# Attention with 32 rows for each head and constants made on the chip, score matmuls not alternating

## Chip, cores and metric

One Trainium2 chip; the kernel runs on its 8 cores, each with two of the sixteen batches and no exchange between them. The metric is the device time in microseconds of the slowest core.

## What is computed

Two transformer-like layers on x of 16 x 256 x 128, in fp32: layer norm and attention a (causal, no bias), layer norm and feed-forward, layer norm and attention b (not causal, with gamma, beta and biases), and the same feed-forward again, each added to x. Both attentions have 16 heads of 8 numbers:

```
q, k, v = split(layernorm(x) @ W_qkv)              # 16 heads of 8
att = softmax(q @ k.T / sqrt(8))                   # a: causal; b: all keys, minus the row's maximum
x = x + (att @ v) @ W_out
tf = sigmoid(gelu(gelu(gelu(h@w1+b1)@w2+b2)@w3+b3)@w4+b4); h = h + coupling(tf) * twist(h)    # three times
```

## The kernel before

A core holds two batches of 256 tokens. An attention is worked in 8 units (`UNITS`), one for each batch and group of four heads: phase p = 0 is attention a (`causal`), p = 1 is b. The instruction order of every engine is written out by hand in `run`: `unit(p, u)` on each engine issues the work of unit u with parts of the following ones mixed in, and `first_unit`, `second_unit`, `first_maxima` and `last_units` are the special orders at the ends. `busy(bank, n)` puts n filler matmuls on zeros into TensorE's queue. Engines meet by semaphores that count.

For fp32 accuracy at one pass, q and k are split into a high part (rounded) and a low part. `make_qk` multiplies x by weights in three matmuls each for k and q, into 96 rows (`SL`): three copies of a group's 32 rows. ScalarE copies the high parts (`high_parts`), VectorE replaces one copy by the low part (`low_parts`). So one matmul with 96 rows of contraction gives all cross terms of a group. To pick one head, k is multiplied by a mask of rows for each of the four heads, into `km` (`mask_k_dve`, `mask_k_act`, `mask_k_pool`), split among three engines.

Each row's maximum is found first: `scores_for_max` computes scores in pieces of up to 512 columns (three pieces a unit in a, where a bf16 matmul adds the causal mask, four in b), VectorE reduces them (`maxima`), `spread_maxima` writes them negated into `mw`, `turn_max` transposes them on TensorE and ScalarE copies them (`max_row`) into rows 96 to 127 of q. Against these stand rows of ones in `km`, written once by `max_rows`. `scores` then has 128 rows of contraction, two matmuls a head, and gives scores minus maximum, transposed. ScalarE takes `exponentials`, in a GpSimd zeroes what lies above the diagonal (`keep_causal_pool`), and `times_v` multiplies by v in 16 matmul records in four column groups. Identity, masks and signs come from DRAM in `const`.

PSUM has 8 banks: three for the pieces (`MX`), two for the scores (`ST`), one for q and k (`GEN`), one for the output (`O`) and one for transposes (`TAIL`).

Of the kernel before, what the change touches and what calls it, by code (L numbers as in the profile page):

```python
# [28 lines left out]
SL = 3 * GW  # L29
# [10 lines left out]
CONST = dict(ident=P, causal_qk=P, cap=P, head_rows=HG, signs=1)  # L40
WEIGHTS_A = dict(wq=D, wk=D, wv=D, wo=D)
WEIGHTS_B = dict(wq=D, wk=D, wv=D, wo=D, bqk=2 * G, bv=D, bproj=D, gamma=1, beta=1)
WEIGHTS_F = dict(w1=D, w1t=D, w2=D // 2, w3=D // 2, w4=2 * P, g1=D // 2, g2=D // 4, g3=P, cb1=1, cb2=1, cb3=1, cb4=1,
# [24 lines left out]
def slots(v):  # L68

    return v.rearrange("p (g r) -> p g r", r=GW).unsqueeze(2).broadcast_to([P, G, 3, GW])  # L70


def in_slots(w):
    return w.rearrange("p g (s r) -> p g s r", s=3)
# [7 lines left out]
def allocate(nc, ctx):  # L82
# [4 lines left out]
    for name, layout in (("const", CONST), ("wa", WEIGHTS_A), ("wb", WEIGHTS_B), ("wf", WEIGHTS_F)):  # L87
        S[name + "_in"] = sb(name + "_in", [P, width(layout)])
        S[name] = views(S[name + "_in"], layout)
    for name, shape, dt in (  # L90
            ("X", [P, NT, D], F32), ("N", [P, NT, D], F32), ("ident_h", [P, P], BF16), ("causal_h", [P, HG, P], BF16), ("zeros_h", [P, 2 * T], BF16),
            ("max_row", [P, HG], F32), ("minus_half", [P, 2], F32), ("ar3", [P, 1], F32), ("ar7", [P, 1], F32), ("cb4", [P, 1], F32), ("gb3", [P, 1], F32),
            ("tiny", [P, 1], F32),
            ("wqkha", [P, 2, G, SL], F32R), ("wqkla", [P, 2, G, SL], F32R),
            ("wqkhb", [P, 2, G, SL], F32R), ("wqklb", [P, 2, G, SL], F32R),

            ("stats", [P, LNS, 2, 6], F32), ("mv", [P, LNS, 2, 2], F32), ("veps", [P, LNS, 2], F32), ("rstd", [P, LNS, 2], F32),

            ("km", [P, G, HG, T], F32R), ("vx", [P, NB, 2, 2 * HG * VB], F32), ("mw", [P, 2, 2, P - SL], F32),
            ("xn", [P, NB, 2, D], F32), ("xnT", [P, NB, T], F32), ("xh", [P, NB, T], F32R), ("xl", [P, NB, T], F32R),  # L100
            ("qk", [P, G, 2, T], F32R), ("rmax", [P, 2, 2, HG], F32), ("probs", [P, 2, HG, 2 * T], F32),
# [15 lines left out]
    for name in (  # L117

            "const_in_sem", "wa_in_sem", "wb_in_sem", "wf_in_sem", "x0_in_sem", "x1_in_sem", "stored",

            "pool_step",
            "busy_ready", "zeroed", "max_rowed", "km_rows", "high_a", "low_a", "high_b", "low_b", "consts_h", "f_ready", "wv_ones",

            "ln_sums", "ln_moments", "vepsr", "rsq",

            "lnr", "xt", "xhr", "xlr", "xtr",

            "vg", "vxr", "osb", "ot", "yn", "yt", "ytc", "pj", "res", "normed", "biased",

            "gen", "hi", "lo", "kmr", "kmr2",  # L130

            "mr", "mt", "mrow", "kept", "kept2", "pv",

            "mx", "red", "st", "ex", "rec_step"):
        sem(name)
# [3 lines left out]
def load_and_prepare(nc, S, x, const, wa, wb, wf):  # L139
# [4 lines left out]
    def load():  # L144
        sp = nc.sync
        sp.dma_start(S["X"][:, 0:2, :], tiles[:, 0:2, :]).then_inc(S["x0_in_sem"], 16)
        sp.dma_start(S["wa_in"][:], wa).then_inc(S["wa_in_sem"], 16)
        sp.dma_start(S["const_in"][:], const).then_inc(S["const_in_sem"], 16)
        sp.dma_start(S["X"][:, 2:4, :], tiles[:, 2:4, :]).then_inc(S["x1_in_sem"], 16)
        sp.dma_start(S["wf_in"][:], wf).then_inc(S["wf_in_sem"], 16)  # L150
        sp.dma_start(S["wb_in"][:], wb).then_inc(S["wb_in_sem"], 16)

    def clear():
# [4 lines left out]
        q.memset(S["max_row"][:], 0.0).then_inc(S["zeroed"], 1)  # L158
        pool.wait_ge(S["zeroed"], 1)
        q.affine_select(out=S["max_row"][:], in_=S["max_row"][:], compare_op=ALU.not_equal, fill=1.0,  # L160
                        base=-SL, pattern=[[-DH, HG]], channel_multiplier=1).then_inc(S["max_rowed"], 1)
        q.memset(S["mw"][:], 0.0)
        q.memset(S["vx"][:], 0.0).then_inc(S["zeroed"], 1)
        pool.wait_ge(S["zeroed"], 2)
# [4 lines left out]

    def max_rows(engine, groups):  # L170
        engine.wait_ge(S["max_rowed"], 1)
        for g in groups:
            dst, src = S["km"][SL:P, g, :, :], S["max_row"][SL:P, :].unsqueeze(2).broadcast_to([P - SL, HG, T])
            if engine is nc.scalar:
                last = nc.scalar.activation(dst, src, ACT.Identity)
            else:
                last = engine.tensor_copy(dst, src)
        last.then_inc(S["km_rows"], 1)
# [22 lines left out]
    def masks():  # L201

        dve = nc.vector
        dve.wait_ge(S["const_in_sem"], 16)
        dve.tensor_copy(S["ident_h"][:], S["const"]["ident"])
        dve.tensor_copy(S["causal_h"][:], S["const"]["causal_qk"].unsqueeze(1).broadcast_to([P, HG, P])).then_inc(S["consts_h"], 1)

    def feed_forward_weights():
        q = nc.gpsimd
        q.wait_ge(S["wf_in_sem"], 16)  # L210
        q.wait_ge(S["const_in_sem"], 16)
        f = S["wf"]

        q.tensor_scalar(f["w1t"], f["w1t"], S["const"]["signs"], None, ALU.mult)
# [11 lines left out]
    step.load, step.clear, step.max_rows = load, clear, max_rows  # L226
    step.high_parts, step.high_parts_dve, step.low_parts = high_parts, high_parts_dve, low_parts
    step.masks, step.feed_forward_weights = masks, feed_forward_weights
# [42 lines left out]
def attention_steps(nc, S):  # L271
# [6 lines left out]
    ident, ps, X = S["const"]["ident"], S["ps"], S["X"]  # L278
    km, vx, mw, xn, xnT, xh, xl, qk, rmax, probs, os_, rec, y, yT = (S[n] for n in (
        "km", "vx", "mw", "xn", "xnT", "xh", "xl", "qk", "rmax", "probs", "os", "rec", "y", "yT"))  # L280
# [3 lines left out]
    TR = GEN  # L284
# [7 lines left out]

    def pool_heads(B):

        return 2 if causal(B) else 3

    def turn_x(B, bank=TAIL):
        pe = nc.tensor  # L300
        pe.wait_ge(S["lnr"], B + 1)
        if B == 0:
            pe.wait_ge(S["const_in_sem"], 16)
# [6 lines left out]
    def make_v(B):  # L310
        pe = nc.tensor
        pe.wait_ge(S["xtr"], B + 1)
        for t in range(2):
# [4 lines left out]
    def make_qk(B, g, banks=(GEN, GEN)):  # L318
# [3 lines left out]
        if g == 0:  # L322
            pe.wait_ge(S["xhr"], B + 1)
            if b == 0:
                pe.wait_ge(S["high_" + phase(B)], 1)
                pe.wait_ge(S["low_" + phase(B)], 2)
        if banks[0] is GEN:
            wait(pe, S["lo"], 2 * u)
        for n in (1, 0):
            part = banks[n][0:SL, n * T:(n + 1) * T]  # L330
# [6 lines left out]
    def pieces(B):  # L337

        if causal(B):
            return [(0, slice(0, HG), P), (1, slice(0, 2), T), (1, slice(2, HG), T)]  # L340
        return [(t, slice(n, n + 2), T) for n in (0, 2) for t in range(2)]

    def piece_number(B, g, j):
        u, of_a = G * B + g, 3 * UNITS
        return 3 * u + j if causal(B) else of_a + 4 * (u - UNITS) + j

    step.piece_count = lambda B: len(pieces(B))

    def scores_for_max(B, g, j):
        pe, u, n = nc.tensor, G * B + g, piece_number(B, g, j)  # L350
        t, heads, keys = pieces(B)[j]
        if j == 0:
            pe.wait_ge(S["lo"], 2 * u + 2)
            pe.wait_ge(S["kmr"], u + 1)
        if heads.stop == HG:
            pe.wait_ge(S["kmr2"], u + 1)
        if n == 0:
            pe.wait_ge(S["consts_h"], 1)
        wait(pe, S["red"], n - 2)
        cols = (heads.stop - heads.start) * keys  # L360
        m = MX[n % 3][:, 0:cols]
        last = pe.matmul(m, qk[0:SL, g, 0, t * P:(t + 1) * P], km[0:SL, g, heads, 0:keys], start=True, stop=True)  # L362
        if causal(B):

            on_diagonal = m.rearrange("p (i k) -> p i k", k=keys)[:, :, t * P:(t + 1) * P]
            last = pe.matmul(on_diagonal, S["ident_h"][:], S["causal_h"][:, heads, :], start=False, stop=True,  # L366
                             skip_group_check=True)
        last.then_inc(S["mx"], 1)

    def turn_max(B, g):  # L370
        pe, u = nc.tensor, G * B + g
        pe.wait_ge(S["mr"], u + 1)
        wait(pe, S["mrow"], u)
        for t in range(2):
            last = pe.matmul(TR[SL:P, t * P:(t + 1) * P], mw[:, u % 2, t, :], ident, start=True, stop=True)  # L375
        last.then_inc(S["mt"], 1)

    def scores(B, g, i):
        pe, u = nc.tensor, G * B + g
        h = HG * u + i  # L380
        if i == 0:
            pe.wait_ge(S["mrow"], u + 1)
        if h == 0:
            pe.wait_ge(S["km_rows"], 2)
        if i == 1 and u % UNITS == 0:
            pe.wait_ge(S["lo"], 2 * u + 4)
        wait(pe, S["ex"], h - 1)
        s, q = ST[i % 2], qk[:, g, 0, :]
        if causal(B):
            pe.matmul(s[:, T:3 * P], km[:, g, i, P:T], q[:, P:T], start=True, stop=True)  # L390
            last = pe.matmul(s[:, 0:T], km[:, g, i, 0:P], q, start=False, stop=True, skip_group_check=True)  # L391
        else:
            for c in range(2):
                last = pe.matmul(s[:, c * T:(c + 1) * T], km[:, g, i, c * P:(c + 1) * P], q, start=True, stop=True)  # L394
        last.then_inc(S["st"], 1)

    def times_v(B, g):

        pe, u, b = nc.tensor, G * B + g, B % NB
        if g == 0:  # L400
            wait(pe, S["osb"], B)
            pe.wait_ge(S["vxr"], B + 1)
        if causal(B):
            pe.wait_ge(S["kept"], u + 1)
# [1283 lines left out]
```

## Time and profile before

| | |
|---|---|
| times of three runs | 163.31, 163.13, 162.49 us |
| median | 163.13 us |
| span of the profiled execution, slowest core | 160.7 us |
| spans of its eight cores | 159.2 to 160.7 us |
| TensorE, VectorE, ScalarE, GpSimd busy | 89%, 73%, 57%, 40% of the span |
| first score matmul of attention a, of attention b | 19.06 us, 91.64 us |

The span runs from the first to the last instruction of the core; a timed run also holds what lies around it, 2.4 us between the median and this span. Filler matmuls count as busy.

### The profile page before, as it was taken

The page shows a single profiled execution, that of the slowest core. Times are in us where ns is not written, and L with a number is a line of the kernel's source. Part 1 is how long each engine was busy: PE and PEld are TensorE (multiplying, and loading weights), DVE is VectorE, ACT ScalarE, POOL GpSimd, SP SyncE. Part 2 cuts the span into 40 slices and gives each one's busy share as a digit, 9 for nine tenths or more (in the row PEclk, how much of TensorE's full clock was granted, in tenths as well). Part 3 has the DMA queues.
Part 4 walks back from the last instruction along what each step waited for, and adds up shares of the span by engine and source line. Part 5 has one row for each costly group of instructions (what it writes and reads, how often), then busy time and mean ns, then how long its engine had stood idle before and what let it go on. Part 6 is the DMA issues. An engine that isn't in the chain of part 4 may idle for free.

```text
span 160.7 us, 2797 instructions; the slowest of 8 cores (159.2 to 160.7 us)
## 1 busy us (share of the span) xinstructions
PE 142.6 (89%) x959; PEld 88.0 (55%) x959; DVE 116.7 (73%) x304; ACT 92.2 (57%) x221; POOL 65.0 (40%) x115
## 2 busy tenths in 40 slices
PE   6589997999999989999949995999999898989880
PEld 2156666677666654464436483687776545446230
DVE  5784967648855549788996979787996606875992
ACT  8244296768866753361543483887885693445330
POOL 7412046495535751303862433042370220189600
PEclk9977999999999996999996599999999999999999
DMA  6710000000000000000000000000000000000011
GB/s 106 235 49 0 0 0 4 2 0 8 0 0 0 4 0 0 0 4 0 0 2 0 0 0 0 4 0 0 6 0 0 0 4 0 2 0 4 2 30 33
DMA packets 1678, 2.01 MB, mean 13 GB/s; under 512 B 128, under 2 KB 1280, under 8 KB 1664
## 3 DMA queue, kind: packets, MB, share of 16 engines
q1 hardware_dynamic: 1664, 1.83, 4.5%
q8 instruction: 8, 0.13, 0.4%
q14 instruction: 6, 0.05, 0.1%
HBM read 1.57 MB, written 0.26 MB: 11 GB/s over the span
## 4 chain that ended last, share of the span: by engine, by line
PE 64%; DVE 17%; ACT 9%; issue 4%; DMA 3%; POOL 1%; SPq 1%; DVEq 0%
PE ps L223 9%; PE ps L362 8%; PE ps L413 7%; PE ps L394 6%; PE ps L375 5%; DVE rmax L570 4%; DMA const_in<-const 3%; PE ps L737 3%; ACT probs L495 2%; PE ps L391 2%; PE ps L767 2%; PE ps L335 2%; PE ps L331 2%; PE ps L332 2%; PE ps L390 2%
## 5 line engine op out<-in xcount | busy, mean ns | idle before, releaser
L570 DVE TENSOR_REDUCE rmax<-ps 128x2 f32<-128x512 f32 (+1 forms) x56 | 36.6, 687 | 10.4 <-PE ps L366 5.1
L495 ACT ACTIVATE probs<-ps 128x384 f32<-128x384 f32 (+1 forms) x64 | 33.3, 542 | 14.6 <-PE ps L391 7.5
L223 PE MATMUL ps<-zeros_h 128*128 128x512 bf16 x103 | 34.1, 440 | 1.4 <-POOL zeros_h L156 1.4
L647 POOL TENSOR_TENSOR km<-qk,const_in 96x512 fp32r<-96x512 f32 (+1 forms) x13 | 16.0, 1234 | 35.1 <-DVE qk L551 18.2
L362 PE MATMUL ps<-km,qk 96*128 96x512 f32 x56 | 23.3, 469 | 1.7 <-DVE qk L551 1.5
L257 POOL TENSOR_TENSOR rstd<-veps,minus_half 128x2 f32<-128x2 f32 x8 | 5.8, 722 | 35.2 <-DVE veps L252 35.1
L413 PE MATMUL ps<-probs,vx 128*32 128x256 f32 (+1 forms) x256 | 17.8, 358 | 0.0
L223 PEld LDWEIGHTS ps<-zeros_h 128*128 128x128 bf16 x103 | 9.4, 111 | 10.4 <-issue 5.9
L394 PE MATMUL ps<-qk,km 128*128 128x256 f32 x64 | 13.8, 313 | 0.7 <-ACT probs L495 0.7
L656 POOL TENSOR_SCALAR_AFFINE_SELECT probs<-probs 128x256 f32<-128x256 f32 x30 | 11.4, 406 | 6.5 <-ACT probs L495 6.4
L394 PEld LDWEIGHTS ps<-qk,km 128*128 128x128 f32 x64 | 10.3, 192 | 6.0 <-ACT probs L495 2.3
L362 PEld LDWEIGHTS ps<-km,qk 96*128 96x128 f32 x56 | 10.3, 197 | 4.3 <-DVE qk L551 1.9
L815 ACT ACTIVATE h<-ps,wf_in 128x256 f32<-128x256 f32 x12 | 5.5, 471 | 12.3 <-PE ps L744 10.6
L375 PE MATMUL ps<-const_in,mw 128*32 128x128 f32 x64 | 10.4, 288 | 1.8 <-DVE mw L578 1.8
L479 ACT ACTIVATE km<-qk,const_in 96x256 fp32r<-96x256 f32 x24 | 11.3, 503 | 0.8 <-DVE qk L549 0.6
L390 PE MATMUL ps<-qk,km 128*128 128x128 f32 x32 | 9.7, 302 | 1.5 <-ACT probs L495 1.5
L413 PEld LDWEIGHTS ps<-probs,vx 128*32 128x32 f32 x256 | 8.4, 109 | 4.3 <-issue 0.7
L391 PE MATMUL ps<-qk,km 128*128 128x256 f32 x32 | 10.0, 333 | 0.0
L549 DVE TENSOR_TENSOR qk<-ps,qk 32x256 fp32r<-32x256 f32 x16 | 6.7, 420 | 4.3 <-ACT qk L465 2.0
L486 ACT ACTIVATE qk<-ps 32x256 fp32r<-32x256 f32 x16 | 6.0, 377 | 6.2 <-PE ps L375 5.7
L551 DVE SCALAR_TENSOR_TENSOR qk<-ps,wb_in,qk 32x256 fp32r<-32x256 f32 x16 | 7.7, 478 | 1.7 <-ACT qk L467 1.3
L375 PEld LDWEIGHTS ps<-const_in,mw 128*32 128x32 f32 x64 | 5.9, 112 | 4.9 <-DVE mw L578 2.3
(147 smaller groups left out, 282.8 us busy)
## 6 DMA issues: line engine op xcount, KB each, us to landing
wf_in<-weights_f SPq DMA_DIRECT2D x1, 436.0 KB, 6.3
wb_in<-weights_b SPq DMA_DIRECT2D x1, 389.0 KB, 6.8
X<-x_in SPq DMA_DIRECT2D x2, 128.0 KB, 3.9
wa_in<-weights_a SPq DMA_DIRECT2D x1, 256.0 KB, 4.6
y_out<-X SPq DMA_DIRECT2D x2, 128.0 KB, 1.9
const_in<-const SPq DMA_DIRECT2D x1, 194.5 KB, 4.7
```

Of the source, the lines that this page charges most:

```text
L223: nc.tensor.matmul(S["ps"][0:rows, bank, :], S["zeros_h"][:, 0:rows], S["zeros_h"][:], start=True, stop=True)
L362: last = pe.matmul(m, qk[0:SL, g, 0, t * P:(t + 1) * P], km[0:SL, g, heads, 0:keys], start=True, stop=True)
L375: last = pe.matmul(TR[SL:P, t * P:(t + 1) * P], mw[:, u % 2, t, :], ident, start=True, stop=True)
L390: pe.matmul(s[:, T:3 * P], km[:, g, i, P:T], q[:, P:T], start=True, stop=True)
L391: last = pe.matmul(s[:, 0:T], km[:, g, i, 0:P], q, start=False, stop=True, skip_group_check=True)
L394: last = pe.matmul(s[:, c * T:(c + 1) * T], km[:, g, i, c * P:(c + 1) * P], q, start=True, stop=True)
L413: last = pe.matmul(O[32 * i:32 * i + 32, n * T + skip:(n + 1) * T], vx[:, b, c, col:col + 32], probs[:, u % 2, i, c * T:(c + 1) * T - skip ...
L479: last = act.activation(km[0:SL, g, i, :], qk[0:SL, g, 1, :].bitcast(F32), ACT.Copy, scale=S["const"]["head_rows"][0:SL, i:i + 1])
L495: act.activation(probs[:, u % 2, i, 0:cols], ST[i % 2][:, 0:cols], ACT.Exp, scale=scale).then_inc(S["ex"], 1)
L570: dve.reduce_max(rmax[:, u % 2, t, heads], MX[n % 3][:, 0:cols].rearrange("p (i k) -> p i k", k=keys), AX).then_inc(S["red"], 1)
L647: pool.tensor_tensor(km[0:SL, g, 0:n, :], qk[0:SL, g, 1, :].bitcast(F32).unsqueeze(1).broadcast_to([SL, n, T]), S["const"]["head_rows"][0: ...
L656: last = pool.affine_select(out=w, in_=w, compare_op=ALU.is_ge, fill=0.0, base=0, pattern=[[0, 2], [1, P]], channel_multiplier=-1)
```

## The change

A head now has 32 rows of its own: three slots (`SLOTS`) of 8 for the high and low parts and one slot whose first row (`ROW`) holds the ones and the maximum. A group's four heads fill 128 rows. `scores` and the pieces of the maxima contract over 32 rows (`rows(i)`), one head at a time, and `km` with its masks is gone. A piece is now one head (four a unit in both attentions, 384 columns in a). A score matmul pair and a piece's pair form a beat: first the head's two, then the piece's two, then in a the mask. `high_parts` writes only a masked rounding (`hm`) and `low_parts` subtracts it over all rows; in b, from the third unit on, ScalarE copies q and k out and GpSimd splits them (`split_qk_pool`). `turn_max` adds q by an identity matmul and the maxima by two more, in one pass each, on 128 rows, and `max_row` copies all rows into `qm`. In b the reduction negates and writes `mw` itself. `make_qk` runs three units ahead; `times_v` is split in halves. `const` is no longer loaded: identity, causal mask and cap are made on GpSimd, signs travel with the feed-forward weights, `weights_a` is loaded in two parts, the second one behind the second half of x.

```diff
-SL = 3 * GW
+SLOTS, SW = 3, 4 * DH
+ROW = SLOTS * DH
...
-        sp.dma_start(S["wa_in"][:], wa).then_inc(S["wa_in_sem"], 16)
-        sp.dma_start(S["const_in"][:], const).then_inc(S["const_in_sem"], 16)
+        sp.dma_start(S["wa_in"][:, 0:FIRST_A], wa[:, 0:FIRST_A]).then_inc(S["wa_in_sem"], 16)
         sp.dma_start(S["X"][:, 2:4, :], tiles[:, 2:4, :]).then_inc(S["x1_in_sem"], 16)
+        sp.dma_start(S["wa_in"][:, FIRST_A:], wa[:, FIRST_A:]).then_inc(S["wav_in_sem"], 16)
...
+        q.affine_select(out=S["ident"][:], in_=S["ident"][:], compare_op=ALU.is_equal, fill=0.0,
+                        base=0, pattern=[[-1, P]], channel_multiplier=1).then_inc(S["ident_made"], 1)
...
+    def split_by_pool(u):
+        return u >= UNITS + 2
...
-        last = pe.matmul(m, qk[0:SL, g, 0, t * P:(t + 1) * P], km[0:SL, g, heads, 0:keys], start=True, stop=True)
+    def max_half(B, g, i, t):
+        part, keys = piece_part(B, g, i, t)
+        last = nc.tensor.matmul(part, qk[rows(i), g, 0, t * P:(t + 1) * P], keys, start=(t == 0), stop=True, skip_group_check=True)
...
+    def mask_max(B, g, i):
...
+        pe.matmul(on_diagonal, S["ident_h"][:], S["causal_h"][:], start=False, stop=True, skip_group_check=True).then_inc(S["mx"], 1)
...
+    def score_half(B, g, i, c):
+        s, k, q = ST[i % 2], qk[rows(i), g, 1, c * P:(c + 1) * P], qm[rows(i), (G * B + g) % 2, :]
...
+    def scores_beside_max(B, g, i, B2, g2, j):
+        before_scores(B, g, i)
+        before_max(B2, g2, j, j == 0)
+        for half in range(2):
+            score_half(B, g, i, half)
+        for half in range(2):
+            max_half(B2, g2, j, half)
+        if causal(B2):
+            mask_max(B2, g2, j)
...
+    def turn_max(B, g):
+        pe.matmul(row[:, 0:T], S["ident_r"][:], qk[:, g, 0, :], start=True, stop=True)
...
+        for t in range(2):
+            last = pe.matmul(row[:, t * P:(t + 1) * P], mw[:, u % 2, t, :], S["ident_r"][:], start=False, stop=True, skip_group_check=True)
...
+    def split_qk_pool(B, g):
...
+        for n in (1, 0):
+            pool.wait_ge(S[("full_q", "full_k")[n]], n_th + 1)
+            pool.tensor_scalar(hp[:, u % 2, n, :], full[:, u % 2, n, :], S["wa"]["low_rows"][:, n:n + 1], S["wa"]["ones_a"][:, n:n + 1],
+                               ALU.mult, ALU.add).then_inc(S["hp_made"], 1)
...
+        pool.tensor_tensor(qk[:, g, :, :], full[:, u % 2], hp[:, u % 2].bitcast(F32), ALU.subtract).then_inc(S["lo_pool"], 1)
...
         def unit(p, u):
+            beat(B, g, 0, n1, 2)
+            if u == 0 and p == 0:
+                att.turn_x(B + 1)
+            if n3:
+                att.make_qk(*n3)
             if u == 5:
                 att.turn_o(B - 1)
+            beat(B, g, 1, n1, 3)
+            if back:
+                att.times_v(*back, (0,))
+            beat(B, g, 2, n2, 0)
...
+            if back:
+                att.times_v(*back, (1,))
             if n1:
                 att.turn_max(*n1)
+            if u == 2:
+                att.make_v(B + 1)
+            beat(B, g, 3, n2, 1)
```

`beat` calls `scores_beside_max`, or `scores` alone where no piece is left. n1, n2 and n3 are the units one, two and three ahead, `back` the one before.

## Rows read from the trace of the kernel before

**Rows 1.** The page's busy times: us, share of the span, instructions.

```profile
PE 142.6 (89%) x959; PEld 88.0 (55%) x959; DVE 116.7 (73%) x304; ACT 92.2 (57%) x221; POOL 65.0 (40%) x115
```

**Rows 2.** Windows in steady attention a and b: start:end, length, busy us by engine, PEclk, DMA.

```profile
28.00:55.00 27.00, 26.04 (x241) 17.84 (x232) 17.42 (x41) 19.95 (x47) 15.64 (x36) 1.00 0.00 2
103.00:117.00 14.00, 14.00 (x123) 10.28 (x126) 11.26 (x24) 11.59 (x26) 4.39 (x3) 1.00 0.01 2
```

**Rows 3.** Timeline of TensorE, one unit of b: start us, length us, instruction.

```profile
109.35 0.50 PE L394 MATMUL ps<-qk,km 128*128 128x256 f32 x2
109.69 0.28 PE L331 MATMUL ps<-xh,wqkhb 128*96 128x256 f32 x1
...
110.40 0.63 PE L362 MATMUL ps<-km,qk 96*128 96x512 f32 x2
110.87 0.65 PE L394 MATMUL ps<-qk,km 128*128 128x256 f32 x4
111.35 0.72 PE L362 MATMUL ps<-km,qk 96*128 96x512 f32 x2
...
112.40 0.30 PE L375 MATMUL ps<-const_in,mw 128*32 128x128 f32 x1
...
113.82 0.50 PE L394 MATMUL ps<-qk,km 128*128 128x256 f32 x2
```

**Rows 4.** Timeline, first score matmul of units 0, 4, 5 and 7 of a.

```profile
19.06 0.31 PE L390 MATMUL ps<-qk,km 128*128 128x128 f32 x1
...
38.63 0.33 PE L390 MATMUL ps<-qk,km 128*128 128x128 f32 x1
...
42.85 0.33 PE L390 MATMUL ps<-qk,km 128*128 128x128 f32 x1
...
52.35 0.33 PE L390 MATMUL ps<-qk,km 128*128 128x128 f32 x1
```

**Rows 5.** Timeline of TensorE in b: starts of units 0, 1, 7; times_v alone.

```profile
91.64 0.71 PE L394 MATMUL ps<-qk,km 128*128 128x256 f32 x1
...
100.04 0.71 PE L394 MATMUL ps<-qk,km 128*128 128x256 f32 x3
...
126.92 1.07 PE L413 MATMUL ps<-probs,vx 128*32 128x256 f32 x16
127.92 0.74 PE L394 MATMUL ps<-qk,km 128*128 128x256 f32 x4
```

**Rows 6.** Timeline of the start: VectorE's first mask copy, TensorE's first piece.

```profile
6.51 0.23 DVE L205 CAST ident_h<-const_in 128x128 bf16<-128x128 f32 x1 [1.00 <-DMA const_in<-const]
...
14.55 0.47 PE L362 MATMUL ps<-km,qk 96*128 96x512 f32 x1
```

**Rows 7.** Timeline at the entry to attention b: TensorE's first piece.

```profile
84.74 0.50 PE L362 MATMUL ps<-km,qk 96*128 96x512 f32 x1 [1.45 <-DVE qk L551]
```

**Rows 8.** Timeline of TensorE: a filler and the next instruction of another tile.

```profile
71.21 0.39 PE L223 MATMUL ps<-zeros_h 128*128 128x512 bf16 x1
71.53 0.60 PE L781 MATMUL ps<-wf_in,h 64*128 64x2 f32 x4
```

**Rows 9.** Groups by line and shape: count, busy us, mean ns, idle before and releaser.

```profile
L570 DVE TENSOR_REDUCE rmax<-ps 128x2 f32<-128x512 f32 x48 | 31.6, 686 | 8.6 <-PE ps L362 4.5 <-PE ps L366 3.5
...
L495 ACT ACTIVATE probs<-ps 128x512 f32<-128x512 f32 x32 | 18.3, 596 | 7.0 <-PE ps L394 6.5
L413 PE MATMUL ps<-probs,vx 128*32 128x256 f32 x192 | 16.1, 386 | 0.0
...
L551 DVE SCALAR_TENSOR_TENSOR qk<-ps,wb_in,qk 32x256 fp32r<-32x256 f32 x16 | 7.7, 478 | 1.7 <-ACT qk L467 1.3
L647 POOL TENSOR_TENSOR km<-qk,const_in 96x512 fp32r<-96x512 f32 x7 | 7.3, 1037 | 16.9 <-DVE qk L549 16.9
...
L467 ACT ACTIVATE qk<-ps,wb_in 96x256 fp32r<-96x256 f32 x16 | 6.6, 464 | 1.5 <-PE ps L335 1.1
...
L970 POOL TENSOR_TENSOR tN<-tN,ct 128x256 f32<-128x256 f32 x2 | 1.4, 724 | 0.2
```

More of the change, by code:

```diff
@@ L335, in make_qk, with piece_part @@
             pe.matmul(part, wh[:, n, g, :], xl[:, b, :], start=False, stop=True).then_inc(S["gen"], 1)
-    def pieces(B):
+    def piece_part(B, g, i, t):
+        u = G * B + g
         if causal(B):
[L340 to L361, printed above, removed]
-        last = pe.matmul(m, qk[0:SL, g, 0, t * P:(t + 1) * P], km[0:SL, g, heads, 0:keys], start=True, stop=True)
-        if causal(B):
[L365 to L368, printed above, removed]
+            return piece_bank(u, i)[:, t * P:P + t * T], qk[rows(i), g, 1, 0:P + t * P]
@@ new lines, in before_scores @@
+    def before_scores(B, g, i):
+        pe, u = nc.tensor, G * B + g
+        if i == 0:
+            pe.wait_ge(S["mrow"], u + 1)
+        wait(pe, S["ex"], HG * u + i - 1)
+    def score_half(B, g, i, c):
+        s, k, q = ST[i % 2], qk[rows(i), g, 1, c * P:(c + 1) * P], qm[rows(i), (G * B + g) % 2, :]
+        if causal(B) and c == 1:
+            part, q = s[:, T:3 * P], q[:, P:T]
+        else:
+            part = s[:, c * T:(c + 1) * T]
+        last = nc.tensor.matmul(part, k, q, start=(c == 0), stop=True, skip_group_check=True)
+        if c == 1:
+            last.then_inc(S["st"], 1)
@@ L373, in turn_max @@
-        wait(pe, S["mrow"], u)
+        row = row_bank(u)
+        wait_row_bank(pe, u)
+        pe.matmul(row[:, 0:T], S["ident_r"][:], qk[:, g, 0, :], start=True, stop=True)
+        if causal(B):
+            pe.wait_ge(S["mr"], u + 1)
+        else:
+            pe.wait_ge(S["red"], HG * (u + 1))
         for t in range(2):
-            last = pe.matmul(TR[SL:P, t * P:(t + 1) * P], mw[:, u % 2, t, :], ident, start=True, stop=True)
+            last = pe.matmul(row[:, t * P:(t + 1) * P], mw[:, u % 2, t, :], S["ident_r"][:], start=False, stop=True, skip_group_check=True)
@@ L376, in turn_max @@
         last.then_inc(S["mt"], 1)
[L378 to L395, printed above, removed]
@@ L408, in times_v @@
         w, n = g % 2, g // 2
-        for c in range(2):
+        for c in chunks:
             for i in range(HG):
@@ L1048, in _, with beat @@
         busy = pre.keep_busy
-        def unit(p, u):
-            ff = ffs[p]
-            (B, g), n1, n2, back = (ahead(p, u, n) for n in (0, 1, 2, -1))
-            b, pieces = B % NB, att.piece_count(B)
-            att.scores(B, g, 0)
-            if u == 0:
-                busy(6, 2)
-            att.scores(B, g, 1)
-            if u == 2:
-                att.scores_for_max(*n1, pieces - 1)
+        def beat(B, g, i, beside, j):
+            if beside:
+                att.scores_beside_max(B, g, i, *beside, j)
+            else:
+                att.scores(B, g, i)
```

688 lines of the change are left out of this document (305 added, 383 removed).

## The prediction, made before the changed kernel ran

> **What bounds the kernel now.** I read the busy shares first, then the stages, then the order of instructions on TensorE in one steady unit of each attention, then what separates one instruction from the next there. TensorE is busy for 89% of the span, though a good part of that is filler matmuls on zeros [rows 1]. In the steady stretches of attention a and b nothing else comes near it: it is busy for 26.04 of 27 us and for 14.00 of 14.00, with ScalarE at 74% and 83%, VectorE at 65% and 80% [rows 2]. So a steady unit is as long as TensorE's queue. In b it repeats every 4.47 us (109.35 to 113.82), and the reader can add it up: first head's scores 0.34, q and k 0.71, two 512-column pieces 0.47, four score matmuls 0.48, then 1.05 for two more pieces and the last head (with a wait on the maxima), then 1.42 for turn_max, times_v and what follows them [rows 3]. In a it repeats every 4.22 us (38.63 to 42.85) [rows 4]. The first two units of b are unlike that: 8.4 us from 91.64 to 100.04 for the first alone [rows 5]. Two other stretches are not TensorE's: the start, where the first piece of the maxima is issued at 14.55 [rows 6], and the entry to attention b, where TensorE waited 1.45 us for VectorE [rows 7].
>
> **What one matmul and one change of tile cost.** Six q/k matmuls of 256 columns take 0.71, so 0.12 each, and four score matmuls 0.48, also 0.12 [rows 3]. A matmul here costs 0.12 whether it has 96 or 128 rows of contraction, so I price one with 32 rows the same. A single 512-column filler takes 0.32 up to the next instruction when that one uses another tile of the array (71.21 to 71.53), while 512 columns in one tile shape take 0.235 [rows 3, 8]. Leaving one tile shape for another therefore costs about 0.1. Weights cannot be loaded ahead over the change: two score matmuls take 0.34 just after a change against 0.24 otherwise [rows 3]. So a change costs 0.2 ahead of 128 columns of fp32 weights, and 0.1 ahead of narrow or bf16 ones. times_v, alone, takes 1.00 with its change, so 0.90 [rows 5].
>
> **The change on TensorE, a steady unit of b.** Added are 8 one-head matmuls for the maxima, beside 8 for the scores, in four beats. In a beat the head's two share one group of 32 rows and the piece's two another. If the second score matmul runs beside the first of the piece, a beat takes 3 x 0.12 = 0.35; if nothing does, 4 x 0.12 = 0.47. The trace has no two neighbouring matmuls in different row groups. The nearest are times_v's 16 records in 0.90 at 0.386 each, which do run side by side in different column groups [rows 5, 9]. I take 0.35. The sum is beats 1.40, q and k 0.71, times_v 0.90, and turn_max as three one-pass matmuls 0.36 (four two-pass ones before). Then come the changes of tile: times_v is split in two and every beat is a 32-row tile, so there are seven (beat 0 to q/k, to beat 1, to times_v, to beat 2, to times_v, to turn_max, to beat 3), five at 0.2 and two at 0.1, 1.2. The next unit also waits for max_row behind beat 3, about 0.15. Together 4.7 against 4.47: +0.25 a unit.
>
> **A steady unit of a.** Beats 1.40, four masks of 256 columns 0.44, q and k 0.71, times_v 0.68 (its second half works on half the columns), turn_max 0.36. The mask matmul uses all 128 rows, so each beat is entered and left by a change: eleven, five at 0.2 and six at 0.1, 1.6. Together 5.2 against 4.22: +1.0 a unit. The bound from below on both is that a 32-row tile drains for free; a then comes to about 3.9 and b to 3.7.
>
> The Trainium skill ("TensorEngine Tiling (Array Packing)", Key Properties) says that changing the tiling mode, not just the tile, drains TensorE. The 0.1 above agrees [rows 8]; by a version of the kernel without that rule a unit of a would be 1.6 shorter.
>
> **The other engines** don't take over. ScalarE in b: 4 x 0.596, two copies at 0.464, and max_row, now on 128 rows, at most 0.464 [rows 9]: 3.8. The km masks are gone. VectorE in b: 4 x 0.686 = 2.7, no low_parts. In a its pieces are 384 wide, between 0.478 (256 wide) and 0.686 (512) [rows 9], say 0.58: 2.3 plus spread and low_parts, 3.3. GpSimd loses km (1.04 a unit in a) and in b gets the split: two operations of 256 elements and one of 512, for which 0.724 and 1.037 are the nearest [rows 9]; 2.5 to 3.6, I take 2.9. It fits into 4.7, but not for the first one: the split of unit 2 starts only after root of batch 1 and holds up beat 2 of unit 0 by about 1.4.
>
> **The stages that are not steady.** At the start the load of const is gone; VectorE waited 1.00 for it [rows 6] and then copied two masks, ahead of the normalised x. It also splits x before it takes up the second batch's sums, and no km is built on VectorE and ScalarE ahead of the first piece. By these I put the first piece at 12.0 in place of 14.55; the fourth piece is one more than the three of before, but the first score matmul waits for less behind turn_max: 15.9 in place of 19.06, -3.2. Clearing of more tiles on GpSimd lies under the loads of x and weights and costs nothing; were it to outlast them, root and the normalised x would be late by as much. At the entry to b VectorE's three km masks go, which stand in its queue ahead of the low_parts that TensorE waited 1.45 for [rows 7]; of the fillers ahead of turn_max one goes, and turn_max is fed sooner. First score matmul of b 2.5 earlier.
>
> **The sum**, up to the start of the last unit of each attention, against the profiled span of 160.7:
> - start: -3.2
> - a, before 19.06 to 52.35 = 33.3 [rows 4]. After: 4.6 for unit 0 (no times_v), 5.2 for 1, 3 and 4, 5.8 for 2 and 5 (v, and the output of batch 0), 3.6 for 6: 35.4, so +2.1; the last unit +0.2
> - entry to b: -2.5
> - b, before 91.64 to 127.92 = 36.3 [rows 5]. After: 5.0 for unit 0 (its stall included), 4.7 for 1, 3 and 4, 5.2 for 2, 5.3 for 5, 3.7 for 6: 33.3, so -3.0; the last unit +0.2
> - waits between engines that a hand-made order of this kind brings, judged by units 0 to 3 of a, which took 4.9 each (19.06 to 38.63) where the steady one takes 4.22 [rows 4], of which I take a fifth, 0.15, for each of 14 units: +2.0
>
> Sum -4.2: a span of 156.5. The median of the runs shown, 163.1, is 2.4 above the span, so 159.0.
>
> **Rivals.**
> - *The row groups run one after the other.* 26 beats with a piece in each attention, 52 in all, at 0.12 more: +6.2, 165.2. It ends on the other side and does so as soon as more than two thirds of the hoped-for overlap is missing (4.2 of 6.2). For it: a matmul of 256 columns and its load of weights both take about 0.12, so loading one after another would be enough to cause it. Against it: the column groups of times_v overlap [rows 9].
>
> The Trainium skill ("TensorE: Matmul & The Clock Gate", Part 3: Packing small matmuls) says that a load of weights overlaps with matmuls in flight only where the row group differs, and that matmuls keep their order. That speaks for one overlap in a beat, 0.35, and against two; no row here shows it.
>
> - *Changes of tile are nearly free for 32-row tiles*, or hidden where TensorE waits anyway. Half the price of the nine more changes in a and five more in b gives back 0.6 x 7 + 0.45 x 7 = 7.3: 152. For it: all prices come from 64-row or narrow tiles and from a matmul or two. Against it: the drain is seen at each of those.
> - *GpSimd's split sets the pace of b.* At 3.6 and behind add_bias and root it would be late by half a microsecond in six units and by 2.1 in the first: +3.5, 162.5, no change worth the name. For it: its chain is copy, two operations, one more. Against it: the result is needed a whole unit later.
> - *The gain at the start and at the entry to b doesn't come* because TensorE's fillers and the second batch's norm hold the first units: +3 to +5, 162 to 164.
>
> **Chances.** 159.0 (156 to 162) 0.35; cheap changes 0.22; serial row groups 0.20; GpSimd 0.11; no gain at the ends 0.12. About 0.5% (0.8 us) is what a measurement of this kernel can tell from no change. Faster takes the first two, and a part of the fourth and fifth: 0.60. Same takes most of the fourth and a part of the fifth: 0.12. Slower takes the serial case and the rest: 0.28. The range of 152.0 to 165.5 reaches to both bounds.
>
> **What the profile after would show.** First score matmul near 16; a steady unit of a near 5.2 and of b near 4.7, with a gap of some 0.2 before each beat and each mask; the first matmul of a piece starting within 0.02 of a head's second one (0.12 later if serial); attention b's first score matmul some 4 us earlier; GpSimd's three operations in b at 2.9 together. A steady unit of a under 4.3 would prove the price of the changes wrong, and with it the forecast.

## The result, and the profile after

The changed kernel takes 200.56 us (median of 6 runs, 199.11 to 202.07), the kernel before beside it 163.19 (6 runs, 162.49 to 163.31). The ratio is 1.2345, 95% interval 1.2285 to 1.2405: 23% slower, where 159.0 was forecast and 165.5 was the range's upper end. (Ratios here are over those runs alone in which the two dies of four cores ran alike, for the changed kernel 200.58 and 202.07; by the medians it is 1.229.) The prediction was wrong.

The page of the changed kernel, its slowest core, number 5: busy times, then TensorE's busy share and the clock that it was granted, in 40 slices of the span. The first line answers to [rows 1].

```profile
span 197.4 us, 2871 instructions; the slowest of 8 cores (173.5 to 197.4 us)
...
PE 182.4 (92%) x1010; PEld 107.7 (55%) x1010; DVE 105.3 (53%) x275; ACT 84.8 (43%) x201; POOL 65.4 (33%) x127
...
PE   7888899999999999889977999999998999989891
...
PEclk9999755555555555999998555555555555999998
```

The same line of the page of the kernel before:

```profile
PEclk9977999999999996999996599999999999999999
```

VectorE and ScalarE have less to do than before, GpSimd about as much. TensorE is busy 40 us longer, and its clock line says why: for more than half of the span (23 of 40 slices), in the body of each attention, it was granted half the clock, 1.2 GHz in place of 2.4. It is not short of work there; the busy digits above those fives are nines but for one eight. The windows of [rows 2], in the changed kernel (core 5), and one more inside attention b (columns as there):

```profile
28.00:55.00 27.00, 27.00 (x151) 16.89 (x151) 10.65 (x21) 11.13 (x24) 6.42 (x19) 0.50 0.01 2
103.00:117.00 14.00, 12.81 (x59) 8.56 (x57) 8.54 (x20) 6.11 (x14) 6.43 (x11) 0.65 0.00 1
125.00:140.00 15.00, 15.00 (x89) 9.50 (x87) 5.75 (x10) 6.84 (x14) 4.97 (x7) 0.50 0.00 1
```

Before, the granted clock was 1.00 in both of its windows [rows 2]. The cores of one execution differ; a core's span goes mostly with its clock:

```profile
core 0: 173.5 us, clock 0.858
...
core 5: 197.4 us, clock 0.693
```

In the six timed executions every core of the changed kernel had a mean clock between 0.689 and 0.875 (48 values), while in the 288 values of the kernel before that were taken beside the experiments none was under 0.945. The metric is the slowest core's, so it gets a core with one of the lowest clocks.

The fall itself, on core 5, by windows (columns as above) and then in TensorE's timeline:

```profile
20.00:21.00 1.00, 0.98 (x7) 0.59 (x7) 1.00 (x3) 1.00 (x4) 0.13 (x1) 1.00 0.06 16
21.00:22.00 1.00, 0.29 (x3) 0.32 (x4) 1.00 (x3) 0.23 (x1) 0.70 (x2) 0.88 0.00 0
22.00:23.00 1.00, 1.00 (x7) 0.78 (x6) 0.17 (x2) 0.49 (x1) 0.07 (x1) 0.50 0.00 0
```

```profile
20.70 0.28 PE L417 MATMUL ps<-causal_h,ident_h 128*128 128x256 bf16 x1
21.71 0.51 PE L443 MATMUL ps<-qm,qk 32*128 32x256 f32 x1 [0.73 <-DVE rmax L655]
...
22.48 0.56 PE L384 MATMUL ps<-xh,wqkha 128*128 128x256 f32 x1
22.84 0.41 PE L385 MATMUL ps<-xh,wqkla 128*128 128x256 f32 x1
23.05 0.41 PE L388 MATMUL ps<-xl,wqkha 128*128 128x256 f32 x1
```

After a wait of 0.73 us for VectorE, the q/k matmuls behind it follow each other at 0.21 us, where 0.12 is the full rate [rows 3]; that pace is how the half clock looks in a timeline. On this core the clock came back only at the feed-forward, in spite of 27.00 us busy of 27.

It doesn't have to be so. Core 0 fell at the same place of the program, behind the same wait (24.8 us), came back at about 28 us, within attention a, and then did the same work at the full clock:

```profile
30.00:45.00 15.00, 15.00 (x144) 9.82 (x145) 9.14 (x21) 9.47 (x22) 6.00 (x17) 1.00 0.01 3
```

At the end of a it fell again (0.51 from 57 to 63 us) and once more in b (0.50 from 103 to 114). So the same instructions, with TensorE busy all the time, run at either level for many microseconds; what the runs below compare is how often and for how long a version is at the lower one.

**The same units at both levels.** One unit of a, by its first turn_max matmul, on core 0 (clock 1.00 there) and then on core 5 (0.50):

```profile
29.79 0.38 PE L468 MATMUL ps<-qk,ident_r 128*128 128x256 f32 x1
30.01 0.33 PE L474 MATMUL ps<-ident_r,mw 128*128 128x128 f32 x2
30.27 0.38 PE L443 MATMUL ps<-qm,qk 32*128 32x256 f32 x1
30.28 0.49 PE L406 MATMUL ps<-qk 32*128 32x128 f32 x2
30.50 0.21 PE L443 MATMUL ps<-qm,qk 32*128 32x128 f32 x1
30.70 0.28 PE L417 MATMUL ps<-causal_h,ident_h 128*128 128x256 bf16 x1
30.92 0.38 PE L443 MATMUL ps<-qm,qk 32*128 32x256 f32 x1
...
34.48 0.39 PE L468 MATMUL ps<-qk,ident_r 128*128 128x256 f32 x1
```

```profile
27.74 0.58 PE L468 MATMUL ps<-qk,ident_r 128*128 128x256 f32 x1
...
35.67 0.58 PE L468 MATMUL ps<-qk,ident_r 128*128 128x256 f32 x1
```

4.69 us at the full clock, 7.93 at half. In b the unit is 4.37 (core 0, 119.51 to 123.88), and 7.2 to 7.6 on core 5.

### The profile page after: what moved, and what is told of

It is laid out like the page before. It is cut to its first block, busy times and chain, and to the rows that moved or that the text cites. A ratio compares the mean times of both kernels' runs of the same rounds, so it can differ in the third digit from the quotient of the medians.

```text
span 197.4 us, 2871 instructions; the slowest of 8 cores (173.5 to 197.4 us)
## 1 busy us (share of the span) xinstructions
PE 182.4 (92%) x1010; PEld 107.7 (55%) x1010; DVE 105.3 (53%) x275; ACT 84.8 (43%) x201; POOL 65.4 (33%) x127
## 4 chain that ended last, share of the span: by engine, by line
PE 73%; DVE 12%; ACT 6%; issue 4%; DMA 2%; POOL 1%; SPq 0%; DVEq 0%; ACTq 0%
PE ps L443 15%; PE ps L494 14%; PE ps L417 5%; PE ps L406 4%; PE ps L384 4%; PE ps L231 4%; PE ps L468 3%; PE ps L388 3%; PE ps L385 3%; PE ps L840 3%; PE ps L474 2%; PE ps L833 2%; DMA wa_in<-weights_a 2%; PE ps L508 2%; PE ps L870 2%
## 5 line engine op out<-in xcount | busy, mean ns | idle before, releaser
L406 PE MATMUL ps<-qk 32*128 32x256 f32 (+1 forms) x128 | 42.4, 457 | 1.4 <-DVE mw L659 0.9
L443 PE MATMUL ps<-qm,qk 32*128 32x256 f32 (+1 forms) x128 | 41.4, 458 | 1.9 <-DVE rmax L655 1.3
L443 PEld LDWEIGHTS ps<-qm,qk 32*128 32x128 f32 x128 | 28.7, 299 | 21.1 <-ACT probs L583 10.7
L659 DVE TENSOR_REDUCE mw<-ps 128x2 fp32r<-128x512 f32 x32 | 21.6, 690 | 27.4 <-PE ps L406 27.2
L655 DVE TENSOR_REDUCE rmax<-ps 128x3 f32<-128x384 f32 x32 | 17.6, 557 | 26.4 <-PE ps L417 26.2
L494 PE MATMUL ps<-probs,vx 128*32 128x256 f32 (+1 forms) x256 | 29.4, 566 | 0.0
L406 PEld LDWEIGHTS ps<-qk 32*128 32x128 f32 x128 | 26.9, 280 | 3.8 <-issue 1.5
L417 PE MATMUL ps<-causal_h,ident_h 128*128 128x256 bf16 x32 | 11.3, 358 | 0.0
L468 PE MATMUL ps<-qk,ident_r 128*128 128x256 f32 x16 | 9.0, 560 | 0.0
L474 PEld LDWEIGHTS ps<-ident_r,mw 128*128 128x128 f32 x32 | 8.3, 315 | 0.6 <-DVE mw L672 0.3
```

The lines of the kernel that those rows point to most:

```text
L406: last = nc.tensor.matmul(part, qk[rows(i), g, 0, t * P:(t + 1) * P], keys, start=(t == 0), stop=True, skip_group_check=True)
L417: pe.matmul(on_diagonal, S["ident_h"][:], S["causal_h"][:], start=False, stop=True, skip_group_check=True).then_inc(S["mx"], 1)
L443: last = nc.tensor.matmul(part, k, q, start=(c == 0), stop=True, skip_group_check=True)
L468: pe.matmul(row[:, 0:T], S["ident_r"][:], qk[:, g, 0, :], start=True, stop=True)
L474: last = pe.matmul(row[:, t * P:(t + 1) * P], mw[:, u % 2, t, :], S["ident_r"][:], start=False, stop=True, skip_group_check=True)
L494: last = pe.matmul(O[32 * i:32 * i + 32, n * T + skip:(n + 1) * T], vx[:, b, c, col:col + 32], probs[:, u % 2, i, c * T:(c + 1) * T - skip ...
```

## The experiments

Theory 1, formed on seeing this: the clock falls because the work is over few of the array's rows. Its rivals are in the expectations. The kernel before, in the runs beside these, took 162.8 to 163.5 (medians). A range of clocks goes from the lowest to the highest core's mean clock, over all cores of all timed executions; the mean of all these values is 0.75 for the changed kernel.

**The order within a beat.** One score matmul, one piece matmul, in turn:

```diff
         for half in range(2):
             score_half(B, g, i, half)
-        for half in range(2):
             max_half(B2, g2, j, half)
```

> In a beat the head's first score matmul, the piece's first, the head's second, the piece's second, in place of head, head, piece, piece; nothing else differs. Theory 1 (TensorE's clock is granted by how full the array is, and 32-row tiles leave it mostly empty): two row groups are then at work at a time, beats shrink by about 0.1 us and the array is fuller in them; the mean clock rises from 0.70-0.86 to over 0.9 and the time falls to 155 to 180 us. Theory 2 (the clock falls because of the changes of tile and the short stops they bring, whatever the rows): the changes stay, so the clock stays near 0.72 and the time near 195 us.

200.53 us (196.42 to 203.04, 6 runs), clock 0.68 to 0.88, mean 0.76. That is where theory 2 had it, and theory 1's 155 to 180 us was missed. But the run doesn't decide between them: in the changed kernel the head's and the piece's matmuls already run in pairs (below), so the edit filled the array no better. The order makes no difference.

**All 128 rows.** `rows(i)` is the whole array, the rest is the changed kernel:

```diff
-        return slice(SW * i, SW * i + SW)
+        return slice(0, P)
```

> The score and piece matmuls contract over all 128 rows in place of one head's 32, so that they don't compute a single head's scores; counts and column widths are as in the changed kernel. Both theories expect the full clock: theory 1 since all rows are at work, theory 2 since most changes of tile are gone. Time 150 to 158 us, a steady unit of attention a at 4.0 to 4.3 us on every core. If the clock stays at 0.5 in attention, both are wrong and the cause lies elsewhere (clocks of the whole chip, the gaps of the order).

162.08 us (8 runs), ratio to before 0.9905 (0.9873 to 0.9936), clock 0.97 to 1.00 in all 64 values, as both theories had it; the 150 to 158 us and the unit of 4.0 to 4.3 were missed (4.82, core 3, 25.77 to 30.59). Instruction for instruction this is the changed kernel, but nearly all changes of tile in the beats are gone with the narrow work. Its page's clock line, and a beat of a (core 3):

```profile
PEclk9959996999999999999999689999999999999999
```

```profile
26.17 0.39 PE L443 MATMUL ps<-qm,qk 128*128 128x256 f32 x2
26.39 0.44 PE L406 MATMUL ps<-qk 128*128 128x128 f32 x2
26.68 0.28 PE L417 MATMUL ps<-causal_h,ident_h 128*128 128x256 bf16 x1
26.81 0.45 PE L443 MATMUL ps<-qm,qk 128*128 128x256 f32 x2
```

Here nothing runs side by side, and the beat takes 0.64 from start to start, with 32 rows 0.65 (30.27 to 30.92). Its matmuls take 0.51 against 0.43; the 0.08 won by two row groups is paid back between the mask and the next beat, 0.22 against 0.13. Over a whole unit 32-row groups gain only 0.13 us at equal clocks (4.69 against 4.82).

**64 rows**, two heads together:

```diff
-        return slice(SW * i, SW * i + SW)
+        return slice(64 * (i // 2), 64 * (i // 2) + 64)
```

> The score and piece matmuls contract over 64 rows, two heads, in place of 32; the scores are of two heads together. There are as many changes of tile as in the changed kernel and the same overlaps. Theory 1: the array is twice as full in the beats, the clock is granted for most of attention, 160 to 175 us. Theory 2: as the changed kernel, within 3 us of 200.

185.22 us (172.31 to 187.76, 5 runs), clock 0.78 to 1.00, mean 0.93. The time is outside both ranges, between them. The order, the count of matmuls and the changes of tile are those of the changed kernel, and only the rows are doubled; the mean clock goes from 0.75 to 0.93. So the rows matter by themselves, with the changes kept. In the profiled execution two cores kept the full clock throughout:

```profile
core 5: 155.1 us, clock 0.998
```

That core shows about what the changed kernel would be at the full clock: first score matmul of a at 17.13, of b at 88.67, a unit of a 4.70.

**More work over all rows.** Ten more matmuls a unit over 128 rows that add nothing to the result:

```diff
-            pe.matmul(part, wh[:, n, g, :], xh[:, b, :], start=True, stop=False)
+            for more in range(4):
+                pe.matmul(part, wh[:, n, g, :], xh[:, b, :], start=True, stop=(more < 3))
...
-        pe.matmul(row[:, 0:T], S["ident_r"][:], qk[:, g, 0, :], start=True, stop=True)
+        for _ in range(5):
+            pe.matmul(row[:, 0:T], S["ident_r"][:], qk[:, g, 0, :], start=True, stop=True)
```

> The changed kernel with repeated matmuls that use the whole array: the first matmul of each q and k product is issued four times in place of once, the first of turn_max five times in place of once; results are the same. That is 10 more matmuls of 256 columns in a unit, 1.1 us at the full clock. Theory 1: if it is the work in the array that holds the clock, the clock is held more often and the time falls below that of the changed kernel in spite of the added work, 170 to 185 us. Theory 2: changes stay, clock stays at half, and ten matmuls more cost 2.2 us in each of 14 units: 225 to 230 us.

191.23 us (188.47 to 191.66, 6 runs), 9 us less than the changed kernel with 160 matmuls more; clock 0.87 to 0.96, mean 0.92. Theory 1 had the direction, though its upper end of 185 was missed by 6; theory 2's 225 is far off. A kernel that gets faster by useless work is bound by its clock.

**More work over 32 rows.** The same number of repeats, of score matmuls:

```diff
-        last = nc.tensor.matmul(part, k, q, start=(c == 0), stop=True, skip_group_check=True)
+        more = (3, 3, 2, 2)[i] if c == 0 else 0
+        for _ in range(1 + more):
+            last = nc.tensor.matmul(part, k, q, start=(c == 0), stop=True, skip_group_check=True)
```

> The changed kernel with 10 more score matmuls in each unit, repeats over 32 rows that write the same result (as many as the 10 repeats over 128 rows of the run more_full_work, which took the time from 200.6 to 191.2 us and the clock to 0.89 to 0.95). Theory 1 (rows at work): these lift nothing, the mean granted clock stays at 0.69 to 0.80 or falls, and the time rises to 210 to 235 us (16 units by 10 matmuls by 0.11 to 0.21 us is 17 to 34 us more TensorE time). Theory 2 (TensorE needs only more busy time of any kind): the clock rises to 0.89 to 0.95 as there, and the time is 185 to 195 us.

225.69 us (224.00 to 229.08, 5 runs), ratio 1.3801 (1.3753 to 1.3848), clock 0.66 to 0.71, as theory 1 had it. Neither run adds a change of tile. It isn't the count of matmuls that lifts the clock; ten over all rows lift it, ten over 32 don't.

**The kernel before, with 32 rows.** Instructions, order and waits are the kernel before's, and only the rows of contraction differ:

```diff
-        last = pe.matmul(m, qk[0:SL, g, 0, t * P:(t + 1) * P], km[0:SL, g, heads, 0:keys], start=True, stop=True)
+        last = pe.matmul(m, qk[0:GW, g, 0, t * P:(t + 1) * P], km[0:GW, g, heads, 0:keys], start=True, stop=True)
...
-            pe.matmul(s[:, T:3 * P], km[:, g, i, P:T], q[:, P:T], start=True, stop=True)
+            pe.matmul(s[:, T:3 * P], km[0:GW, g, i, P:T], q[0:GW, P:T], start=True, stop=True)
```

> The kernel before, with its score and piece matmuls contracting over the first 32 rows alone (it leaves out the low parts and the maximum from the scores); number, order, waits and columns of all instructions stay, and no matmul changes the array's row tile beside another head. Theory 1 (TensorE's clock follows how many of the array's rows are at work): the granted clock falls from 0.96 to 0.98 to below 0.9 in most cores, the attention stages show 0.50 in places, and the time is 175 to 205 us. Theory 2 (the clock falls for what only the changed kernel does: alternating row groups, its waits, its order): clock and time stay, 162 to 165 us.

206.24 us (204.16 to 208.40, 6 runs), clock 0.76 to 0.92. Theory 2, by which it took something that only the changed kernel does, is out. Theory 1's range was missed by a microsecond. Between 32-row and wider matmuls the tile changes here too, so this run does not tell narrow work from changes of tile. The clock line of its page:

```profile
PEclk9979996655555555589999855555999985699999
```

**128 rows in attention b alone:**

```diff
-    def rows(i):
-        return slice(SW * i, SW * i + SW)
+    def rows(i, B):
+        return slice(SW * i, SW * i + SW) if causal(B) else slice(0, P)
```

> The changed kernel with 32 rows per head in the causal attention and 128 rows (heads not separated, so attention b's result is another) in attention b. Theory 1: the clock stays at 1.00 in b's stage (it showed 0.50 from 110 to 155 us in the changed kernel) and falls in a's alone, so the time is between those of the changed kernel and of full_rows (200.6 and 162.1 us): 175 to 187 us. Theory 2 (the level falls once and hardly comes back whatever follows): over 190 us.

182.53 us (182.01 to 183.17, 5 runs), ratio 1.1228 (1.1192 to 1.1264). The page's clock line has its fives in attention a alone:

```profile
PEclk9996555555555555569999999999999999999998
```

This is in theory 1's range (175 to 187), and the loss is made stage by stage: about 18 us in attention b (200.56 to 182.53) and 20 in a (182.53 to 162.08).

**128 rows for the pieces, or for the scores, alone.** In `full_pieces` the two operands of `piece_part` and `max_half` become `qk[0:P, ...]`; in `full_scores` those of `score_half`:

```diff
-        s, k, q = ST[i % 2], qk[rows(i), g, 1, c * P:(c + 1) * P], qm[rows(i), (G * B + g) % 2, :]
+        s, k, q = ST[i % 2], qk[0:P, g, 1, c * P:(c + 1) * P], qm[0:P, (G * B + g) % 2, :]
```

> The changed kernel with the maximum pieces' matmuls over all 128 rows (heads not separated in the maximum, which a softmax row allows as long as nothing overflows) and the score matmuls still over 32 rows, beside them in the same order. If what counts is how much of TensorE's work is over few rows, half of it restored gives a clock between 0.69 to 0.86 (32 rows) and 0.97 to 0.99 (128 rows), with the half level in fewer slices, and 175 to 190 us, much like the 64-row version (185.2 us). If any stretch with 32-row matmuls is enough to pull the clock, it stays within 3% of the changed kernel, 195 to 203 us.

> The counterpart: score matmuls over 128 rows (heads not separated, so the result is another), pieces over 32. The two forms have nearly the same number of columns, so the first theory expects the same 175 to 190 us as for the pieces; a time that differs from that run's by more than 5% would say that it is the place of a matmul in the unit, or its kind, that matters and not the rows.

225.43 us (224.07 to 225.99, 6 runs) and 218.51 (210.76 to 225.30, 4 runs). Both expectations failed, and so did theory 1 in its simple form: with half of the narrow matmuls made full, the clock is hardly higher than with all of them narrow (0.68 to 0.96, mean 0.77, and 0.67 to 0.98, mean 0.81, against 0.75), where 64 rows for all gave 0.93. And at either clock the unit is longer. Core 1 of `full_scores`, at 1.00, turn_max of two units and then one beat:

```profile
27.18 0.39 PE L468 MATMUL ps<-qk,ident_r 128*128 128x256 f32 x1
...
32.83 0.39 PE L468 MATMUL ps<-qk,ident_r 128*128 128x256 f32 x1
...
52.14 0.43 PE L443 MATMUL ps<-qm,qk 128*128 128x256 f32 x2
52.49 0.49 PE L406 MATMUL ps<-qk 32*128 32x128 f32 x2
52.92 0.28 PE L417 MATMUL ps<-causal_h,ident_h 128*128 128x256 bf16 x1
```

The unit is 5.65 us, the beat's matmuls 0.78 up to the mask: a 32-row and a 128-row matmul don't lie side by side, and every beat has one more change of tile. At half clock a unit of `full_pieces` takes 10.03 (core 0, 32.40 to 42.43) against 7.93.

**Changes of tile almost without narrow work.** Left was how much the pauses at changes do, next to the rows. All score and piece matmuls are over 128 rows, and one of 16 columns over 32 rows stands ahead of each head's scores:

```diff
+        if c == 0:
+            few = slice(SW * i, SW * i + SW)
+            nc.tensor.matmul(part[:, 0:16], qk[few, g, 1, 0:P], qm[few, (G * B + g) % 2, 0:16],
+                             start=True, stop=True, skip_group_check=True)
         last = nc.tensor.matmul(part, k, q, start=(c == 0), stop=True, skip_group_check=True)
```

> The version with 128 rows everywhere (162.1 us, clock 0.97 to 0.99; heads not separated), with one matmul of 16 columns over 32 rows ahead of each head's scores, which the score matmul then overwrites: nearly all work stays over all rows, but every beat gains two changes of tile. It separates what the version with full pieces (225.4 us) left mixed: rows and the pauses at changes between 32-row and 128-row tiles. If what counts is the rows that the work is over, the clock stays at 0.95 to 0.99 and only the changes are paid: a unit of a goes from 4.82 to about 5.6 us and the time to 172 to 180 us. If the changes of tile (or any 32-row matmul in a beat) are what lowers the clock, it falls to 0.7 to 0.85 as with the full pieces, and the time is 200 to 230 us.

Between the two, in an instructive way. The median of 5 runs is 206.87 us: one execution took 179.36, four 204.48 to 207.04. In the first every core kept 0.95 to 0.99, with a unit of a of 6.06 (core 0, 27.62 to 33.68; 1.24 more than without, for four times two changes and a tiny matmul). In each of the others one to three cores of eight fell to 0.81 and needed 202 to 205 us, as the others kept 172 to 180: 8 of 40 values under 0.9, where the version without changes had none of 64 and the changed kernel 48 of 48. So breaks in dense work over all rows, each with a tiny narrow matmul, make a fall possible, and narrow work makes it the rule. What exactly the chip weighs in either isn't settled by these runs; nor what starts a fall or ends it, as core 0 above shows both within one stage; nor why ten full matmuls more in a unit raised the clock and eight turned from narrow to full did not.

**The other half of the change alone.** The kernel before with its constants made by GpSimd, no transfer of them, and `clear` split in two:

```diff
-        sp.dma_start(S["const_in"][:], const).then_inc(S["const_in_sem"], 16)
...
+        q.affine_select(out=S["ident"][:], in_=S["ident"][:], compare_op=ALU.is_equal, fill=0.0,
+                        base=0, pattern=[[-1, P]], channel_multiplier=1).then_inc(S["ident_made"], 1)
```

> The kernel before with the change's other half alone: identity, cap and causal mask made by GpSimd, the transfer of the constants gone (head rows and signs ride with the first weights). The first normalisation no longer waits for the constants: theory 1 (start shortened): first score matmul 0.5 to 3 us earlier than 19.06 us in the trace and the time 0.5 to 3 us below the kernel before, 160 to 162.7 us. Theory 2 (the weights' landing and GpSimd's queue set the start anyway): no change, within 0.5% of 163.2 us. The clock stays at 0.95 to 0.98 in both.

161.80 us (161.09 to 162.05, 6 runs) against 162.83, ratio 0.9933 (0.9912 to 0.9955). This half of the change is worth 1 us, and the version beats both kernels. On core 5 the first piece and the first score matmul are issued at:

```profile
12.31 0.48 PE L371 MATMUL ps<-km,qk 96*128 96x512 f32 x1
...
16.84 0.31 PE L399 MATMUL ps<-qk,km 128*128 128x128 f32 x1
```

14.55 and 19.06 before [rows 4, 6]. Of these 2.2 us less than half arrives at the end: the median is 1.0 lower, the slowest core's span 0.7 (160.0 against 160.7). The slowest core is another one now, core 6, and there the first score matmul came at 18.39, only 0.6 earlier than before (18.99); why, stands with the ends below.

## Why the prediction was wrong

- **What bounds the kernel: right, and not enough.** A steady unit is as long as TensorE's queue in all versions. But the prediction read the granted clock, 1.00 in [rows 2], as a constant of the chip. It depends on the work. **The step that failed is the first of the pricing: every matmul and every change of tile was priced at the full clock**, "so I price one with 32 rows the same". The sum and all five cases shared that step, so the range could not hold the time.
- **What it cost.** A mean clock says how long a core was at the half level, namely twice what the mean lacks to 1, times the span: 2 x 0.307 x 197.4 = 121 us on core 5, 2 x 0.142 x 173.5 = 49 on core 0. Against the 155.1 of the 64-row core at full clock they lost 42.3 and 18.4, that is 0.35 and 0.37 us for each microsecond at half clock.
- **A steady unit.** 4.69 in a (5.2 forecast, 4.22 before) and 4.37 in b (4.7, 4.47 before), at full clock. In a the direction was right and the size 0.5 too high; in b a unit got 0.10 shorter where 0.25 longer was forecast. From the mask into a 32-row beat it takes 0.22 against 0.13 within one shape, so a change costs the 0.1 of the drain; the added price for weights, 0.1 each time, was too much.
- **Serial row groups: wrong.** The piece's first matmul starts 0.01 after the head's first (30.27 and 30.28), not beside its second. In b all four lie in two pairs:

```profile
117.50 0.38 PE L443 MATMUL ps<-qm,qk 32*128 32x256 f32 x1
117.51 0.38 PE L406 MATMUL ps<-qk 32*128 32x256 f32 x1
117.72 0.27 PE L443 MATMUL ps<-qm,qk 32*128 32x256 f32 x1
117.73 0.27 PE L406 MATMUL ps<-qk 32*128 32x256 f32 x1
117.93 0.64 PE L494 MATMUL ps<-probs,vx 128*32 128x256 f32 x8
```

 That is 0.43 for the beat and the change behind it, against 0.35 + 0.1 forecast: the price was nearly right with another picture behind it. The four stand head, head, piece, piece in the queue, and the alternating version gives the same picture.
- **Cheap changes of tile:** this rival takes 0.6 off a unit of a and 0.45 off one of b; at the full clock they came out 0.5 and 0.3 under the forecast. Its mechanism is mostly true; its time could not show, as it priced the changes at the full clock too.
- **GpSimd's split sets the pace: wrong.** Two operations of 554 ns and one of 1,270 are 2.38 (2.9 forecast), well inside the unit:

```profile
L748 POOL TENSOR_SCALAR hp<-full,wa_in 128x256 fp32r<-128x256 f32 x12 | 6.5, 554 | 22.3 <-ACT full L561 22.3
L752 POOL TENSOR_TENSOR qk<-full,hp 128x512 fp32r<-128x512 f32 x6 | 7.6, 1270 | 0.5
```

- **The ends.** First piece 9.86 on core 5 (12.0 forecast), first score matmul 16.75 (15.9): 2.3 gained of 3.2; among other things it waits 0.61 for the maxima of the four pieces:

```profile
16.75 0.35 PE L443 MATMUL ps<-qm,qk 32*128 32x256 f32 x1 [0.61 <-DVE rmax L655]
```

 Core 5 is one of the five cores that began early (16.75 to 17.80). On cores 0, 2 and 6 the first score matmul came at 19.81 to 20.66, no earlier than in the kernel before (18.18 to 19.06 over its cores): for them the rival without a gain at the start came true, though not for the reason that it gives. On these three GpSimd got its part of splitting the weights before or just after VectorE began to normalise x (on core 0 at 4.77 and 4.84 us), went on with its clearing, and VectorE's two operations took 2.90 to 3.14 us; on the other five GpSimd began after them and they took 0.60. Cores 0 and 6 of `before_consts` (2.39 us) and core 1 of `full_rows` (2.90) show the same, and the last is that execution's slowest core, 161.9 against 156.9 to 157.7. That the overlap with GpSimd is the cause is read from the order in time, and no run changed it; if so, the clearing on GpSimd, which the prediction put at nothing, is not free on every core.

 At full clock attention b would begin at 88.67, where the terms up to there give 89.2 (91.64 - 3.2 + 2.1 + 0.2 - 2.5, and half of the 2.0 for waits). The span of 155.1 stands against a sum of 156.5; a core that begins 3 us later, as those three, would be over the sum.

So the working comes near for a kernel that keeps the full clock, but by luck as much as by its terms: the units were put too long, the gain at the start too large. For this one it was of no use.

The Trainium skill ("TensorE: Matmul & The Clock Gate", Part 1: The HAM clock gate) says that the clock is set by how busy the engine was. Taken as the profile's busy share, the trace contradicts it: 27.00 us busy of 27 at 0.50. What agrees is that the level depends on what TensorE is given to do.

The Trainium skill ("TensorE: Matmul & The Clock Gate", Part 3: Packing small matmuls) has matmuls in strict order, from which the prediction argued for one overlap in a beat. The records above show two, and the piece's first matmul starts ahead of the head's second, which stands before it in the queue (117.51 and 117.72).

## What to carry to other kernels

Read the granted clock as a result of the matmul mix, and ask of every change on TensorE whether it puts the same work on fewer of the array's rows or breaks it up with changes of tile; if so, a case with the stage at half the clock belongs among the rivals, priced at 1.7 times its length (7.93 to 4.69). A busy TensorE is no sign of a full clock, and one core at the full clock says nothing of the other seven. Where a stage falls, compare its matmul spacing on cores with different clocks before looking at waits, and split a change with two halves: one here was worth 1 us, and all of the 37 lost came with the other.

## What the runs showed of the hardware

- Matmuls over 32 rows, with TensorE busy 15.00 us of 15, ran at a granted clock of 0.50 (1.2 GHz) for 45 us and more at a stretch (30 to 75 us on core 5), but on core 0, from 30 to 45 us, at 1.00, again 15.00 us busy of 15; with 128 rows in the same order it was 0.97 to 1.00 in all of 64 core values.
- With the order and the changes of tile kept, the mean clock over all cores and executions was 0.75 with 32 rows and 0.93 with 64.
- The level is the core's own: in one execution cores had 0.69 and 0.86, and with full rows and changes of tile seven stayed at 0.95 to 0.99 while one was at 0.81.
- Two row groups of 32 rows work side by side in pairs (starts 0.01 apart), whichever way they alternate in the queue; a 32-row and a 128-row matmul don't, and a change from a 128-row matmul to 32-row ones costs about 0.1 us at the full clock (0.22 against 0.13).
